# Loop order of the small attention matmuls: contexts over batches, scores along diagonals

## What was changed

In `scores` and `context` the two loops over batches and head groups are reordered. In `context` the inner loop now runs over the batches. In `scores` the inner loop runs over the batches too, and the head group advances with the batch, so that four matmuls in a row have four different `b` and four different `j`. Operands, outputs, waits and signals are the same.

```diff
@@ scores @@
-                for b in range(BT):
-                    for j in range(HJ):
+                for r in range(HJ):
+                    for b in range(BT):
+                        j = (b + r) % HJ
                         lo = s * P + b * S
                         ins = pe.matmul(PS[S * b:S * b + S, j, 0:P], QT[32 * j:32 * j + 32, lo:lo + S],
                                         KM[32 * j:32 * j + 32, s * BT + b, :, :].rearrange("d h k -> d (h k)"), start=True, stop=True)
@@ context @@
-                for b in range(BT):
-                    for j in range(HJ):
+                for j in range(HJ):
+                    for b in range(BT):
                         ins = pe.matmul(bank(f"C{s}", g)[S * b:S * b + S, j * GV:(j + 1) * GV], PT[:, j, b * S:b * S + S], VB[:, s % 2, b, j, :],
                                         start=True, stop=True)
```

## The program it belongs to

```python
scores = jnp.einsum('bhqd,bhkd->bhqk', q / math.sqrt(HEAD_DIM), k)
scores = scores + attention_bias
scores = jnp.where(src_mask, -jnp.inf, scores.astype(jnp.float32))
probs = jax.nn.softmax(scores, axis=-1).astype(v.dtype)
ctx = jnp.einsum('bhqk,bhkd->bhqd', probs, v)
```

## Where the time went without the edit

| | |
|---|---|
| time, median of three | 580.71 us |
| the profiled execution's own time | 580.5 us |
| its span | 578.7 us |
| TensorE matmuls busy (PE) | 422.0 us, 73% |
| TensorE weight loads busy (PEld) | 335.1 us, 58% |
| VectorE busy (DVE) | 366.5 us, 63% |
| ScalarE busy (ACT) | 300.1 us, 52% |
| GpSimd busy (POOL) | 325.9 us, 56% |

### One profiled run, no edit

One profiled execution on the slowest core, in us unless ns is written; L12 is line 12 of the kernel. 1 busy time (PEld: TensorE's weight loads), 2 busy tenths in 40 slices (PEclk: granted clock), 3 DMA queues, 4 the chain that ended last, 5 costly groups with the idle time before them and its releaser, 6 DMA issues.

```text
span 578.7 us, 17950 instructions
## 1 busy us (share of the span) xinstructions
PE 422.0 (73%) x5519; PEld 335.1 (58%) x5520; DVE 366.5 (63%) x1086; ACT 300.1 (52%) x532; POOL 325.9 (56%) x385
## 2 busy tenths in 40 slices
PE   0323242342999988999997058999999999999980
PEld 0212131232888877888886026767777767778750
DVE  0478888768344434444442368999889999856563
ACT  0441222211566655666664035576777888876760
POOL 3577766675677990600002788777768665333330
PEclk9999999999999999999998567999999999999996
DMA  6489777742355333222111111101100100000011
GB/s 161 86 260 169 146 140 139 141 99 78 98 127 131 88 75 79 72 68 63 58 51 35 48 42 29 36 22 25 25 21 25 41 12 20 21 3 20 4 35 36
DMA packets 119191, 40.92 MB, mean 71 GB/s; under 512 B 86702, under 2 KB 113186, under 8 KB 119138
## 3 DMA queue, kind: packets, MB, share of 16 engines
q1 hardware_dynamic: 113906, 29.43, 23.1%
q0 software_dynamic: 5232, 10.77, 6.6%
HBM read 27.90 MB, written 12.27 MB: 69 GB/s over the span
## 4 chain that ended last, share of the span: by engine, by line
PE 62%; DVE 16%; issue 7%; SPq 4%; POOL 4%; ACT 3%; DMA 2%; DVEq 1%; POOLq 0%; ACTq 0%
PE W L1459 12%; PE PS L1468 10%; PE W L1570 5%; PE W L1529 5%; PE W L1579 5%; PE W L1548 4%; PE PS L1387 3%; PE W L1538 3%; PE W L1493 3%; PE PS L1518 2%; DVE xn L942 2%; SPq L385 2%; PE PS L1452 2%; POOL ROOM L601 1%; PE W L1506 1%
## 5 line engine op out<-in xcount | busy, mean ns | idle before, releaser
L1459 PE MATMUL W<-EXP,hid 128*128 x568 | 81.7, 287 | 10.2 <-issue 6.5
L1146 DVE TENSOR_TENSOR hid<-PS,B1E 128x512 f32<-128x512 f32 x71 | 49.1, 691 | 60.2 <-PE PS L1468 43.2
L1459 PEld LDWEIGHTS W<-EXP,hid 128*128 128x128 f32 x568 | 69.5, 193 | 22.9 <-issue 21.9
L1468 PE MATMUL PS<-ROOM 128*128 128x128 f32 x568 | 77.6, 281 | 0.9 <-ACT ROOM L766 0.9
L556 POOL DMA_INDIRECT expert_in_rows<-ROOM,pos_g x64 | 63.9, 999 | 24.2 <-issue 18.8
L770 ACT ACTIVATE hid<-hid 128x512 f32<-128x512 f32 x71 | 44.7, 630 | 55.0 <-DVE hid L1146 54.4
L1468 PEld LDWEIGHTS PS<-ROOM 128*128 128x128 f32 x568 | 71.4, 197 | 1.6 <-issue 1.6
L774 ACT ACTIVATE ROOM<-EXP 128x512 f32 x72 | 45.3, 630 | 11.3 <-DVE eight_at L1108 4.2
L623 POOL TENSOR_TENSOR EXP<-EXP,mx 128x512 f32<-128x512 f32 x32 | 33.7, 1052 | 31.1 <-DVE mx L1221 30.8
L582 POOL TENSOR_TENSOR BIAS<-BIAS,ot x32 | 39.4, 1266 | 15.9 <-DMA BIAS<-fside_Bx16xSxS_dram 15.9
L1154 DVE TENSOR_TENSOR ROOM<-W,B2E 128x128 f32<-128x128 f32 x71 | 20.7, 291 | 36.5 <-PE W L1459 22.2
(11 more groups left out here) (282 smaller groups left out, 974.3 us busy)
## 6 DMA issues: line engine op xcount, KB each, us to landing
BIAS<-fside_Bx16xSxS_dram SPq DMA_DIRECT2D x128, 64.0 KB
ROOM<-expert_in_rows SPq DMA_DIRECT2D x71, 64.0 KB
expert_out_rows<-ROOM SPq DMA_DIRECT2D x71, 64.0 KB
EXP<-L_cond_exp_w_dram SPq DMA_DIRECT2D x1, 2048.0 KB, 9.3
out_dram<-ot SPq DMA_DIRECT2D x8, 256.0 KB, 2.3
expert_in_rows<-ROOM,pos_g POOLq DMA_INDIRECT x64
w<-L_cond_W_dram SPq DMA_DIRECT2D x2, 256.0 KB
B2E<-L_cond_exp_b_dram SPq DMA_DIRECT2D x1, 512.0 KB, 8.1
```

The source lines that it names most:

```text
L1146: dve.tensor_tensor(hid[:, 0, 2 + c, :].rearrange("p (c n) -> p c n", c=FC), PS[:, c, :].rearrange("p (c n) -> p c n", c=FC), bc(B1E[:, ba ...
L1459: ins = pe.matmul(W[2 + c][:, 0:P], hid[:, 0, 2 + c, k * P:(k + 1) * P], W2E[:, bass.ds(last_expert, 1), k, :].rearrange("p o d -> p (o d) ...
L1468: ins = pe.matmul(PS[:, c, k * P:(k + 1) * P], w1_slot[c][:, k * P:(k + 1) * P], tile_inT[:, c, :], start=True, stop=True)
```

## Measured

The kernel now needs 1.2% less time.

The changed kernel takes 573.18 us (median of four runs, 571.91 to 574.55), the kernel before beside it 580.06 us. The ratio is 0.9878, with a 95% interval of 0.985 to 0.9905. Run again beside the kernel before, it took 571.11 us against 580.06 us, a ratio of 0.9847 (0.9823 to 0.9871). The change makes the kernel about 7 to 9 us faster.

What follows compares the result with a forecast made beforehand. From about 381 to 540 us TensorE was taken as the limit. Savings of 1.7 us (contexts) and 0.2 us (diagonals) a round, held to 1.3 by VectorE, gave 580.7 - 7.8 = 572.9 us over six rounds; predicted 573.0, range 565.0 to 581.5.

Steps and rivals of the forecast that it cites:

- scores' diagonals: In the scores pieces: also changing column groups between matmuls saves 0 to 0.1 us a piece, 0.2 us a round.
- contexts piece: In context: walking the four column groups cuts a piece from 0.85 to 0.43 us, 1.7 us a round.
- the stage ahead: Outside about 381 to 540 us: nothing counted as gained, because other engines' chains set the time there.
- TensorE sets the pace of the rounds: From about 381 to 540 us: TensorE is busy for all 26.29 us of a round, so shorter pieces end it earlier.
- The strongest rival: In context: weight loads keep 0.85 us; scores slow from 0.43 to 0.53 us; 583.1 us; chance of slower 0.07.
- VectorE takes over part of the limit: In the rounds: 24.4 us would fall just under VectorE's 24.57 us, so 1.3 us a round is counted.

## Review

### Why the prediction was right, and where a step was off

The main cause of the measured time is the loop order of the contexts alone: with that hunk alone the kernel took 571.24 us against 580.69 us (0.9842), with the scores' diagonals alone 580.70 us (1.0002). A contexts piece went from 0.85 to 0.40 us because matmuls in a row now go to four column groups of the array (of 32 columns each) instead of one. The starts of the single instructions show it: eight to a column group, 33 ns apart in either order, but the four runs of eight start 158 ns apart before the change and 7 ns apart after it.

The prediction was 573.0 us, and 573.18 us was measured. That the two meet within 0.2 us is partly luck: run again, the same kernel took 571.11 us, and misses of the sum offset each other. The scores' diagonals were counted at 0.2 us a round and six rounds in full, which is too much (23 of the 32 contexts pieces, 5.75 rounds' worth, lie there); the contexts piece and the stage ahead were counted for too little. The steps:

- *TensorE sets the pace of the rounds, so a shorter piece ends them earlier.* Right. Leaving another 0.88 us of matmuls a round (those that add the residual) out of the kernel before shortened its first steady round by 0.89 us and three middle rounds by 2.68 us.
- *The contexts are slow because they queue in one column group; walking the groups brings the piece to the scores' 0.43 us.* Right in mechanism, and 0.03 us short in size: 0.40 us. The evidence from the other side: the values piece, which walked the groups, went from 1.01 to 2.39 us when it was made to stay in one for eight instructions in a row, and the kernel from 580.7 to 619.7 us. Its instructions follow at 109 ns in a group in either order, and its four runs start 467 ns apart instead of 7. The queueing is not complete: a run starts while the last three instructions of the run ahead are still to come. The Trainium skill, page "TensorEngine Tiling (Array Packing)", section "Tiling Modes", says that tiles of the array work independently and can load weights and multiply in parallel; the 0.40 us across the groups and the 2.39 us in one agree with it. The Trainium skill, page "TensorE: Matmul & The Clock Gate", section "Part 3: Packing small matmuls — row/col tiling", lets a weight load overlap matmuls under way only where their row groups differ. The contexts use all four row groups in every instruction, so by that rule the order of the column groups would bring their loads nothing; 32 loads and 32 matmuls in 0.40 us, where one matmul lasts 201 ns, differ from it, and the measurement decides.
- *The strongest rival, that a 128x32 weight load sets the 26.6 ns of a contexts instruction in either order.* Wrong: across the groups the same loads run at 12.5 ns an instruction. Inside a group the step is 33 ns for 36 streamed columns and 109 ns for 128, with a weight of the same size.
- *The diagonals bring 0 to 0.1 us a scores piece, 0.2 us a round.* This term missed: no gain can be seen. Scores pieces stay at 0.43 us, and the kernel with them alone at 580.7 us. The 32 instructions of a scores piece mostly start 6 to 7 ns apart in either order.
- *VectorE takes over part of the limit, so 1.3 of 1.9 us a round arrive, 7.8 us in six rounds.* Right in size: a middle round went from 26.29 to 24.86 us, 1.43 us (74.59 us for three), and all steady rounds together gained 8.28 us. But the 1.3 us did not follow from the rows: VectorE's 24.57 us as the floor would have left 1.7 us. And the mechanism was drawn too simply. VectorE is busy for only 22.98 to 23.91 us of the new middle rounds: by the chain of waits, what holds them is a path from VectorE by GpSimd and ScalarE back to TensorE, with its gaps; no run tested these three engines one by one. That TensorE no longer sets the pace of the three middle rounds is shown: leaving the residual's 0.88 us a round out of the changed kernel pays 0.31 us over all three, where it paid 2.68 us before the change. The first round and the last two are still TensorE's: there the same cut pays 0.99 and 1.74 us, where it paid 0.89 and 1.78 us before.
- *Nothing is gained outside the steady rounds.* Nearly right. The stage ahead, with nine contexts pieces, gained 0.50 us of a possible 4.05.

So of the 14.4 us cut from TensorE (32 pieces, 0.45 us each), 4.05 lie ahead of the rounds, where TensorE is busy for 63 of 90 us, and brought 0.5; 10.35 lie in the rounds and brought 8.28. Of the 2.07 us that did not arrive there, 0.86 us was no cut of TensorE's busy time, which fell by 9.49 us because the pieces overlap their neighbours, and 1.21 us is new idle time of TensorE. The kernel's own spread of about 2 us comes on top: one GpSimd gather of 2.00 instead of 0.95 us and experts that ended 1.13 us later account for most of the 3.5 us between the starts of the rounds in two profiles of the changed kernel.

### What to carry to other kernels

Where small matmuls with 32-column weights stay in one column group for several instructions, as here, let the column group change from one to the next. The sign in a profile is a piece whose time per instruction hardly follows the columns that it streams: 26.6 ns for 36 columns beside 31.6 ns for 128. The 32x32 scores, whose matmuls already alternated between row groups, gained nothing that can be seen. Before counting a cut on the busiest engine in full, look at how busy the next one is, and at how far the piece overlaps its neighbours: here a fifth of the cut was lost, somewhat more than half of it as new idle time of TensorE, with VectorE busy for 22 to 25 us of a round of 26.3.

### What the runs showed of the hardware

- An indirect gather on GpSimd took 2.00 us instead of 0.95 in two of the nine profiles, at the same place (325.56 and 325.80 us). In both the steady rounds started over 3 us later than in the profile of the changed kernel without it.
